# Second edge stage of a graph network: statistics and relus spread between the tiles' work in place of runs of eight

**Profile.** One profiled execution on the slowest core, in us unless ns is written; L12 is line 12 of the kernel. 1 busy time (PEld: TensorE's weight loads), 2 busy tenths in 40 slices (PEclk: granted clock), 3 DMA queues, 4 the chain that ended last, 5 costly groups with the idle time before them and its releaser, 6 DMA issues. The chain is left out here.

```text
span 3637.8 us, 85213 instructions
## 1 busy us (share of the span) xinstructions
PE 2558.9 (70%) x16950; PEld 2178.5 (60%) x16950; DVE 3057.5 (84%) x15101; ACT 2163.3 (59%) x6676; POOL 1535.2 (42%) x1308
## 2 busy tenths in 40 slices
PE   0000699999999488865676777774477398888888
PEld 0000599999998377754666666663355266666666
DVE  7899799999999877768889899888744599999996
ACT  4788566666666244435656666563244377777775
POOL 2344555555553388864444444440377211111111
PEclk9999999999999699988989998897799699999999
DMA  4777322222221155541111111110011355555553
GB/s 185 297 281 277 134 80 87 87 87 80 87 87 58 26 69 68 69 58 46 44 46 48 43 46 48 45 44 10 23 50 50 113 127 131 133 130 131 132 136 51
DMA packets 149392, 340.43 MB, mean 94 GB/s; under 512 B 41514, under 2 KB 84554, under 8 KB 138496
## 3 DMA queue, kind: packets, MB, share of 16 engines
q0 software_dynamic: 89664, 121.73, 18.0%
q1 hardware_dynamic: 59584, 217.37, 16.6%
HBM read 178.80 MB, written 167.15 MB: 95 GB/s over the span
## 5 line engine op out<-in xcount | busy, mean ns | idle before, releaser
L884 PE MATMUL e_tp<-weights_all,e_normed 128*128 128x128 f32 x1176 | 211.9, 293 | 522.6 <-DMA e_normed<-table_g,dst 372.2
L937 ACT COPY e_turned<-e_tp 128x384 f32<-128x384 f32 x980 | 467.5, 477 | 57.2 <-PE e_tp L884 56.2
L884 PEld LDWEIGHTS e_tp<-weights_all,e_normed 128*128 128x128 f32 x1176 | 154.9, 155 | 552.3 <-issue 412.5
L1447 POOL DMA_INDIRECT out<-a_rows,row x196 | 311.8, 1591 | 151.5 <-ACT a_rows L1523 126.5
L1689 POOL DMA_DIRECT2D out<-f_o x98 | 83.5, 852 | 692.0 <-DVE f_o L1748 684.7
L857 POOL DMA_INDIRECT e_rows<-out,src x196 | 199.9, 1020 | 380.7 <-ACT e_u L974 325.8
L857 POOL DMA_INDIRECT e_normed<-table_g,src x196 | 203.9, 1040 | 306.3 <-PE e_tp L884 282.0
L1523 ACT COPY a_rows<-a_out 128x160 f32<-128x160 f32 x394 | 115.4, 293 | 331.5 <-DMA out<-a_rows,row 185.7
L1479 PE MATMUL a_out<-weights_l,a_turned 128*128 128x160 f32 x788 | 205.8, 343 | 115.2 <-ACT a_turned L1518 111.7
L896 PE MATMUL e_mm<-weights_l,e_turned 128*128 128x160 f32 x784 | 191.7, 328 | 124.0 <-ACT e_turned L937 121.7
L1063 DVE TENSOR_TENSOR e_parts_a<-e_mm,edge_y 128x288 f32<-128x288 f32 x392 | 179.3, 458 | 113.6 <-ACT e_msg L946 71.8
(11 more groups left out here) (302 smaller groups left out, 10018.4 us busy)
## 6 DMA issues: line engine op xcount, KB each, us to landing
n_x<-in_x SPq DMA_DIRECT2D x28, 1120.0 KB, 7.6
out<-n_x SPq DMA_DIRECT2D x28, 1120.0 KB
table_g<-n_g SPq DMA_DIRECT2D x28, 1120.0 KB, 4.9
table_agg<-e_fill SPq DMA_DIRECT2D x49, 640.0 KB
f_x<-out SPq DMA_DIRECT2D x49, 640.0 KB
f_agg<-table_agg SPq DMA_DIRECT2D x49, 640.0 KB, 4.1
out<-f_o POOLq DMA_DIRECT2D x98, 320.0 KB, 4.5
r_rad_in<-in_attr SPq DMA_DIRECT2D x49, 128.0 KB
```

What stands on the lines that cost most here:

```text
L884: last = nc.tensor.transpose(tp[:, slot, c * P:(c + 1) * P], src[:, c * P:(c + 1) * P], w["ident"])
L937: nc.scalar.copy(turned[:, KINDS.index(kind), j % RING], tp[:, slot, 0:3 * P]).then_inc(tp_moved, 1)
L1447: dma = nc.gpsimd.indirect_dma_start(table, to, rows[:, i % EG], None, bounds_check=bound, oob_is_err=False, compute_op=ALU.add)
```

**Starting point.**

| what | value |
|---|---|
| time, median of 3 runs | 3643.23 us (3642.63 to 3644.43) |
| the profiled execution | 3639.49 us, span 3637.8 us |
| mean granted clock of TensorE | 0.939 |
| VectorE (DVE) busy in the whole span | 3057.5 us, 84% |
| busy from 2100 to 2200 us: PE, DVE, ACT, POOL | 73.22, 91.72, 62.05, 47.24 us; granted clock 0.91 |
| `negm` (L1176), one per step | 49 times, from 1645.2 to 2468.2 us |

**Computes.**

```python
h = jnp.maximum(_layernorm(x, axis=-1), 0.0)
# per node row: s, v = _eq_ln(h): each of the two parts divided by its own root mean square
ms = src_s[edge_src] + dst_s[edge_dst]
mv = src_v[edge_src] + dst_v[edge_dst]
h = jax.nn.silu(_ln(edge_scalars @ rw1 + rb1, rg1, rbe1))
...
w = h @ rw3 + roff
w1, w2, w3, w4, w5 = jnp.split(w, [C0, 2 * C0, 2 * C0 + C1, 2 * C0 + 2 * C1], axis=1)
o0a = w1 * ms
o0b = w4 * (jnp.einsum('eud,ed->eu', mv, Y1) / SQ3)
o1a = (w2 * ms)[:, :, None] * Y1[:, None, :]
o1b = w3[:, :, None] * mv
o1c = w5[:, :, None] * (jnp.cross(mv, Y1[:, None, :]) / SQ2)
ls, lv = _eq_lin(ds, dv, lin_ws, lin_bs, lin_wv)
```

**Modification.** Three things change. The row statistics yield after each block of rows; two are taken ahead of tile 0 and the rest between its operations, in place of eight ahead of it. The relus are made in three parts, at B1 (blocks 0 to 2), A1 (3 to 5) and B2 (6 and 7), in place of one run of eight at A1. Four of the eight pairs of relu statistics are taken ahead of tile 2 and the rest between its operations.

```diff
-                def relu(g):
+                RELUS = {"BA": {("B", 1): range(0, 3), ("A", 1): range(3, 6), ("B", 2): range(6, K)}, "A": {("A", 1): range(K)}, "B": {}}
+
+                def relu(g, rows_of):
                     act.wait_ge(negm_ready, g + 1)
                     act.wait_ge(ns_ready, 2 * g)
                     act.wait_ge(nv_ready, K * g)
-                    for k in range(K):
+                    for k in rows_of:
                         nc.scalar.activation(u[:, k], rows[:, k], ACT.Relu, bias=negm[:, k:k + 1]).then_inc(u_ready, 1)
...
                             if j == 0:
                                 vectors(at["A"], 1)
-                            if norm and j == 1:
-                                relu(at["N"])
                             if norm and j == 3:
                                 vectors(at["N"], 0)
+                        if layer == 1 and norm and (kind, j) in RELUS[kinds]:
+                            relu(at["N"], RELUS[kinds][kind, j])
...
                         if k % 2 == 0:
                             dve.wait_ge(gathered[k // 2], 32 * g + 32)
                         n = t.mark(v.bn_stats(stats[:, 0, k], rows[:, k]))
-                    yield
+                        yield
...
                         if norm and j == 0:
                             pieces = row_stats(t, at["N"])
-                            next(pieces)
+                            for k in range(K // 4):
+                                next(pieces)
                         if norm and j == 1:
                             straight(pieces)
                             pieces = iter(())
                         if norm and j == 2:
                             pieces = row_factors(t, at["N"])
-                            for k in range(K):
+                            for k in range(K // 2):
                                 next(pieces)
                         tile(t, at, j, kinds, lambda: next(pieces, None))
```

More of the change, by code:

```diff
@@ L999, in body @@
                                 vectors(at["A"], 1)
-                            if norm and j == 1:
-                                relu(at["N"])
                             if norm and j == 3:
                                 vectors(at["N"], 0)
+                        if layer == 1 and norm and (kind, j) in RELUS[kinds]:
+                            relu(at["N"], RELUS[kinds][kind, j])
                 act.wait_ge(zeroed, ZEROED)
                 if layer == 1:
-                    relu(0)
+                    relu(0, range(K))
                     vectors(0, 0)
```

**Outcome.** Slower: a run takes 2.7% more time than it did.

The kernel takes 3741.07 us with the change (median of 4 runs, 3739.64 to 3745.68), against 3642.93 us before (4 runs, 3641.64 to 3644.43): a ratio of 1.0271, with a 95% interval from 1.0254 to 1.0289. It is 98 us slower.

A forecast was written before the change was run, and what follows sets the result against it. VectorE, busy some 90% of each step, was taken to bound the second edge stage; 1.5 us removed less 1.2 us added gave 0.3 us by 48 steps, 14 us off 3643: 3629 us, range 3600 to 3656.

The forecast's parts named there:

- VectorE sets the pace: Second edge stage: VectorE is busy some 90% of each step of about 17.1 us; the change can only move its waits.
- The waits that the change was to remove: VectorE's waits in each step, 0.61 us for gathered rows and most of 0.89 us for messages: 1.5 us removed.
- The later tiles get their messages in time: Later tiles of a step: three-row relus stop holding back the copy TensorE needs, removing most of 0.89 us.
- comes early and waits about 0.9 us: Next step's first tile: with only two statistics in front instead of eight, VectorE waits about 0.9 us for the message.
- The factor r four places later: Tile 2: four statistics moved there push r behind the logits and three more operations, adding some 0.6 us.
- From r on, the chain is fixed: From r through ScalarE, TensorE and back: fixed length, next first copy 2.2 us and message 3.7 us behind r.
- the strongest way to the other side: TensorE's idle times merge into over 3 us, its clock halves in the chain: 0.4 us a step, 3662 us; slower 0.21.
- The sum at the full clock: Each step: 1.5 us removed, 1.2 us added, so 0.3 us won, 14 us over 48 steps.
- The term for the bias: Tile 0: the relus' bias comes late, so ScalarE and then tile 1's message may be held 0.3 to 0.5 us more.

**Why the prediction was wrong.**

The main cause: TensorE's granted clock fell to its lower level in the one stretch of the step where the other engines wait for it. The time from the row factor r to the first message of the next step runs through ScalarE, TensorE and ScalarE again. It took 4.14 us on the mean before and 5.64 us after; the mean clock in it was 0.89 and became 0.56. When 18 matmuls that nothing reads were put into TensorE's idle time ahead of that chain, with all else left as changed, the clock in the stretch was 1.00, the chain 3.67 us, and the kernel took 3645.71 us in place of 3741.07. The same means put into the kernel before gave 3619.73 us in place of some 3642. So of the 98 us, about 26 us (3645.71 less 3619.73) are lost near the full clock, by the order of the work, and the other 72 or so are what the low clock costs more than it did before (95 us in place of 22).

By parts of the change the same loss reads otherwise. The relus alone in three parts, put into the kernel before, took 3682.77 us, 41 us more: they lengthened the stretch from r to the message from 4.14 to 5.63 us and shortened the rest of the step from 13.01 to 12.35. The two spreads of statistics on top made 3741.07, 58 us more: the stretch stayed at 5.6 us and the rest went up to 13.60. Both runs are at the low clock. Outside the stretch the step went from 13.01 to 13.60 us, 28 us over 48 steps and close to the 26 above: what is left of a gain by the relus and a larger loss by the statistics.

Point by point:

- "VectorE sets the pace": it was too simple. The step is a loop: VectorE's work from the first message to r, and then the chain from r to the next step's first message, in which VectorE has only a little to do. Before, eight row statistics in a row filled most of it; afterwards VectorE was busy for 79% of 2000 to 2400 us (316.88 us) in place of 90% (360.85 us), with the same work in each step.
- The waits that the change was to remove: that for gathered rows went, from 14.1 us in 400 us to none; TensorE's wait for turned tiles, by which the run of eight relus stopped it for some 2 us in the middle of each step, fell from 59.1 to 14.7 us. The relus in three parts alone, put into the kernel before, cut the part of the step outside the chain from 13.01 to 12.35 us. This step of the reasoning held.
- "The later tiles get their messages in time", which was to win most of 0.89 us a step: it failed. With the change and the idle matmuls VectorE still waited 22.8 us in 23 steps, 0.99 us each, for messages, now in tiles 0 and 1 (0.24 and 0.76 us in the step from 2106 us on). In the kernel before, that wait came mostly from the clock: with idle matmuls it was 3.5 us in 400 us.
- VectorE "comes early and waits about 0.9 us" at the first tile: at the full clock this was right, 21.7 us in 23 steps, 0.94 us. At the low clock it was 1.9 us, and 1.6 us more for the message right behind.
- The factor r four places later, "some 0.6 us": right. With the relus in three parts and the row statistics in their run of eight, spreading the relu statistics took the rest of the step from 12.35 to 12.95 us.
- "From r on, the chain is fixed" at 3.7 us: this is the step that failed and that set the outcome. It was taken from one step at the full clock, and the chain's length hangs on what TensorE did before it. The change made TensorE finish its tiles earlier and r come later; its idle time ahead of the first tile went from 2.2 to 5.0 us, and the clock went down behind that.
- The prediction named this, short idle times of TensorE that merge into one and a halved clock behind it, as the strongest way to the other side, with 0.4 us a step and 3662 us. The mechanism was right and the size was not: the chain alone grew by 1.5 us on the mean. The trace of the kernel before had the size: three of its chains between 1700 and 2420 us ran at 0.50 and took 6.0 us, against 3.7 us at 1.00. It was given as the less likely case, though the prediction's own reading, the stop in the middle of the step gone and r later, pointed to it.
- The sum at the full clock was off as well: 0.3 us a step were to be won, and the step went from 16.68 to 17.31 us, 0.63 us lost, when both kernels had idle matmuls. The sum had 1.2 us as added, but the terms that the prediction names, 0.6 for r, 0.9 at the first tile and 0.3 to 0.5 for the bias, add up to 1.8 to 2.0 us, and it doesn't say which of them overlap. With these the sum would have given 0.3 to 0.5 us a step lost, on the side where it came out. The term for the bias was there in the trace: three row statistics, the sum and the bias now stand among tile 0's operations behind its message, ScalarE waits for the bias (0.56 us in each step) and makes three relus before the message of tile 1, and VectorE waits for that (0.76 us in the step from 2106 us on, with the idle matmuls):

```profile
2109.86 1.07 ACT L981 ACTIVATE e_u<-e_rows,e_negm 128x160 f32<-128x160 f32 x3 [0.56 <-DVE e_negm L1183]
...
2111.19 0.29 ACT L953 COPY e_msg<-e_mm 128x160 f32<-128x160 f32 x1
```

```profile
2111.62 0.46 DVE L1070 TENSOR_TENSOR e_parts_a<-e_mm,edge_y 128x288 f32<-128x288 f32 x1 [0.76 <-ACT e_msg L953]
```

The Trainium skill describes such a loop, in TensorE: Matmul & The Clock Gate, HAM oscillation — how this bites in real kernels: a TensorE that waits for a while between bursts of matmuls falls to the lower clock and begins each burst slowly. This trace agrees: idle for 4.95 us, then 4.90 us of work at a clock of 0.50. Here the waiting was for VectorE and ScalarE, not for a transfer.

What stays open: with the relus put back into one run in the changed kernel the time was 3757.61 us, 16 us above the changed kernel, and the execution that was profiled is its shortest, so this difference isn't explained. A kernel with the relus in three parts, the statistics as before and idle matmuls to hold the clock up was not tried. If the rest of its step stayed at 12.35 us, as with the relus alone in three parts, and the chain took 3.67 us, the step would be 16.0 us in place of 17.15, and the time about 3590 us: an estimate.

**What to carry to other kernels.**

Before work is moved, find the chain in which the engine with the most work waits for the others, and keep independent work ready to fill it: a run of eight like operations may look like a clump and yet stand where it fills such a chain. Then ask what the move does to TensorE's idle times: several short ones that become a long one ahead of such a chain can cost more than the waits that were removed, since the chain is then run at half the clock. Cheap matmuls that nothing reads, put into that idle time and done before the real work comes, show in one run how much of a loss is the clock.

**What the runs showed of the hardware that was not expected.**

- Idle matmuls are worth real time: 18 of them in each step took 95 us off, though they add 4.2 us of work for TensorE in each. In the kernel before, 13 of them in each step took 22 us off.
- An idle time of some 2 us can already be followed by the low clock. In the kernel before, TensorE waited 2.05 us, was back at work at 2112.36 us, and the window from 2112.4 to 2116.5 us shows a clock of 0.61. Between 1700 and 2420 us there were 41 such waits of 2.05 us: the 4.1 us behind 25 of them show a clock of 0.59 to 0.67, those behind the other 16 a clock of 1.00.
- The clock makes the chain come in a few lengths, not in a spread: 3.7 us at 1.00, 4.9 to 5.3 us at 0.65 to 0.73, 5.8 to 6.1 us at 0.50 to 0.53. A mean over steps hides which it is.
- The length of the idle time just ahead doesn't decide the clock alone. In the changed kernel with the relus back in one run, chains behind 3.0 to 3.5 us of idle time ran at 1.00 and others behind 2.8 to 2.9 us at 0.50 to 0.66. Behind 4 us and more, no chain of any of these kernels was above 0.70.
